# A two-layer graph convolution with a feed-forward network on one core: second selections moved ahead, one-hots and additions of the first-node matrix alternated over two rounds

## The chip, the core and the metric

The kernel runs on one core of a Trainium2 chip. The metric is the device time of one execution in microseconds (us); lower is better. The core has five engines with instruction streams of their own: TensorE (PE in the profile, PEld for its weight loads), VectorE (DVE), ScalarE (ACT), GpSimd (POOL) and SyncE (SP). They meet at semaphores. A "q" behind an engine's name in a row means its sequencer, which runs register instructions, branches, waits and DMA issues.

## The reference

The input is a graph of 6250 nodes with 256 features and 100,000 weighted edges that are sorted by destination. Cut to what matters:

```python
def _gcn(x, W, b, src, dst, w, n):
    h = x @ W
    agg = jax.ops.segment_sum(w[:, None] * h[src], dst, num_segments=n)
    return agg + b
...
h = _gcn(f1, W1, b1, src, dst, values, N)            # f1: layer-normed x
x = _leaky(jnp.concatenate([h, root1], axis=1))
x = _leaky(_gcn(x, W2, b2, src, dst, values, N))
x = _leaky(jnp.concatenate([x, root2], axis=1) @ Wl + bl)
...
# then x + x', layer norm, and a feed-forward network (256 -> 1024 -> 256, gelu)
# whose rows are scaled by a router's weight for the best half of the nodes
```

The costly part is the segment sum, once for each of two layers: for every edge a row of 256 numbers is fetched by its source and added, weighted, to its destination.

## The kernel before

**Edges and windows.** Nodes stand in 49 windows of 128, edges in 784 tiles of 128. Four tiles make a group and three groups (q = 0, 1, 2) a round. Each layer goes through 52 rounds of 12 tiles, from the last destinations to the first. POOL gathers each tile's 128 source rows from HBM into a ring of six groups with one indirect DMA (line 466); before it refills a group it waits for `group_used`. DVE writes for each tile a 128x128 selection `S` (line 1254: edge weight where the destination matches, else zero), and PE multiplies selection by rows and sums four tiles in PSUM (line 757, `sums`, two passes a tile). DVE then adds the sum to the window's accumulator (line 1262, `add_last`). The sums use two PSUM banks in turn: sum i waits until the addition of sum i-2 is made (`acc_step`), and the addition called `add_last(i)` adds sum i-1, so it runs one sum behind.

**Second selections.** Where a group's four tiles reach into a second window, the same rows are summed again with a second selection `S_more` (DVE line 1358 shifts the destinations, then four instructions of line 1254; PE waits for `more_ready`). In DVE's `edge_round` (line 1332) a group goes: `add_last`, the selection `S` for the group after next (`select_ahead`), then `S_more` if there is one, then other work, then the addition of the first sum.

**Work between the groups.** In layer 0 a finished window goes through ACT (line 563, `stage`), PE (turned, line 888), PE `second_layer` (lines 900 and 903), PE `h_step0` (line 912), ACT (line 589, `yT`) and DVE `z_step0` (line 1244, `zT`), one window a round, with `z_step0` in group 0, the turn and `second_layer` behind group 1 and `h_step0` behind group 2. In layer 1 DVE normalises, and PE runs the feed-forward network (lines 954, 956, 967) between the groups; there DVE's `add_block` (line 1271) adds a dense block that PE makes first in the round (line 824).

**The first-node matrix.** The 160 tiles with the lowest destinations are not gathered. In rounds 1 to 40 of layer 0 they are built into a matrix, four tiles a round: DVE makes two one-hots for each (lines 1302 and 1303, `hot_tiles`, in group 0), PE multiplies them (line 790, `build_tiles`, behind group 1), and DVE adds the four products to the matrix (line 1317, `add_tiles`, at the end of group 2 of the same round). In rounds 41 to 50 the matrix meets the rows of layer 0 in ten chunks: DVE copies (line 1323, group 0), PE multiplies (line 805, `dense_chunk`, behind group 1), DVE adds (line 1330, `add_chunk`, end of group 2).

Each engine does its work in the order in which it is written; there is no planner. PE's order in a round of layer 0 is: sum 0, sum 1 (and a second sum where there is one), matrix products, turn, `second_layer`, sum 2, `h_step0`.

## Time and profile before

| | |
|---|---|
| runs, us | 2123.78, 2128.65, 2131.58 (median 2128.65) |
| the profiled execution, us | 2138.75 (span 2137.0) |
| PE busy | 1692.0 us, 79% |
| DVE busy | 1182.9 us, 55% |
| POOL busy | 1210.5 us, 57% |
| ACT busy | 372.2 us, 17% |
| chain that ended last, share | PE 46%, DVE 21%, issue 16%, DVE's sequencer 15% |
| granted TensorE clock, mean | 0.92 |

The shares are averages over stages. Layer 0 runs from 70 to 906 us (matrix products until 755, chunks from there), layer 1 from 956 to 2042. So the profile is read by stage. A busy PE is not a PE at its peak, and register work of a sequencer is not counted as busy.

### The profile page before, as it was taken

How to read it: one execution, taken by the hardware profiler on the slowest of the kernel's cores; microseconds unless marked ns; L12 is line 12 of the kernel's file. 1: busy time of each engine (PE TensorE's matmuls, PEld its weight loads, DVE VectorE, ACT ScalarE, POOL GpSimd, SP SyncE). 2: the span in 40 equal slices, each digit the busy share in tenths (PEclk: the TensorE clock that was granted, in tenths of full speed). 3: DMA queues.
4: the chain of work that ended last, by engine and by line, in shares of the span. 5: the costliest groups of instructions: out<-in, count | busy, mean ns of one | idle time of the engine just before them, and what ended most of it. 6: DMA issues, size and time to landing. Idle time of an engine off the chain costs nothing.

```text
span 2137.0 us, 40077 instructions
## 1 busy us (share of the span) xinstructions
PE 1692.0 (79%) x7053; PEld 1347.3 (63%) x7054; DVE 1182.9 (55%) x4251; ACT 372.2 (17%) x930; POOL 1210.5 (57%) x1280
## 2 busy tenths in 40 slices
PE   1467777777878798977788878887888888888888
PEld 1355566566666677855566666666776676766666
DVE  8666566655666644535445454444555555444557
ACT  5400011110111111110111212211221122122231
POOL 4566667766777777747744545444554555555300
PEclk9898899988999899979899999988999999999987
DMA  8533333333333375474422323222232333223203
GB/s 253 166 91 93 88 102 104 104 93 93 111 113 113 111 264 149 146 227 120 120 75 76 94 76 91 76 69 72 80 96 77 90 100 89 84 85 88 67 1 120
DMA packets 120804, 227.96 MB, mean 107 GB/s; under 512 B 25944, under 2 KB 79640, under 8 KB 120126
## 3 DMA queue, kind: packets, MB, share of 16 engines
q0 software_dynamic: 59808, 163.13, 26.4%
q1 hardware_dynamic: 49548, 54.19, 7.9%
q10 hardware_dynamic: 11410, 10.26, 1.5%
q14 instruction: 30, 0.25, 0.0%
q8 instruction: 8, 0.13, 0.0%
HBM read 201.30 MB, written 26.19 MB: 106 GB/s over the span
## 4 chain that ended last, share of the span: by engine, by line
PE 46%; DVE 21%; issue 16%; DVEq 15%; ACT 1%; DMA 1%; ACTq 0%; POOL 0%
PE ps_agg L757 18%; PE ps_dn L956 9%; PE ps_up L967 7%; DVE S L1254 4%; DVEq L1311 2%; DVEq L1335 2%; PE ps_up L805 2%; DVE S_more L1254 2%; PE ps_agg L824 2%; DVEq L1254 2%; PE ps_o L1000 2%; PE ps_dn L954 2%; DVE acc L1262 2%; DVEq L1356 1%; DVE acc L1271 1%
## 5 line engine op out<-in xcount | busy, mean ns | idle before, releaser
L466 POOL DMA_INDIRECT ring<-conv_rows,idx x612 | 585.9, 957 | 477.9 <-DVEq L1348 324.5
L466 POOL DMA_INDIRECT ring<-normed_rows,idx x600 | 577.7, 963 | 262.0 <-issue 166.2
L757 PE MATMUL ps_agg<-ring,S 128*128 (+1 forms) x2496 | 606.8, 389 | 123.8 <-DVEq L1422 43.0
L757 PEld LDWEIGHTS ps_agg<-ring,S 128*128 128x128 f32 x2496 | 474.0, 194 | 212.3 <-issue 150.3
L1262 DVE TENSOR_TENSOR acc<-acc,ps_agg x406 | 170.7, 421 | 536.4 <-PE ps_agg L757 397.0
L757 PE MATMUL ps_agg<-ring,S_more 128*128 (+1 forms) x736 | 258.3, 512 | 254.9 <-DVE S_more L1254 129.2
L757 PEld LDWEIGHTS ps_agg<-ring,S_more 128*128 128x128 f32 x736 | 178.9, 254 | 321.0 <-issue 289.7
L1254 DVE TENSOR_SCALAR S<-iota,dstc,wc 128x128 f32<-128x128 int16 x1264 | 353.2, 364 | 3.8 <-issue 3.8
L956 PE MATMUL ps_dn<-fw2s,hT 128*128 128x256 f32 x848 | 222.4, 419 | 0.0
L956 PEld LDWEIGHTS ps_dn<-fw2s,hT 128*128 128x128 f32 x848 | 172.2, 209 | 45.1 <-issue 20.6
L967 PE MATMUL ps_up<-xnT,fw1s 128*128 128x256 f32 x800 | 188.2, 389 | 7.5 <-ACT hT L609 7.5
L967 PEld LDWEIGHTS ps_up<-xnT,fw1s 128*128 128x128 f32 x800 | 154.8, 196 | 30.9 <-ACT hT L609 9.5
L1271 DVE TENSOR_TENSOR acc<-acc,ps_agg 128x512 f32<-128x512 f32 x52 | 35.7, 687 | 168.3 <-PE ps_agg L824 168.3
L563 ACT ACTIVATE stage<-acc 128x256 f32 (+1 forms) x98 | 40.8, 416 | 491.3 <-DVEq L1355 485.4
L1254 DVE TENSOR_SCALAR S_more<-iota,dmore,wc 128x128 f32<-128x128 int16 x368 | 104.5, 360 | 11.8 <-DVE dmore L1358 3.2
L1317 DVE TENSOR_TENSOR xs<-xs,ps_up 128x245 f32 x160 | 65.8, 411 | 58.9 <-DVE xs L1317 29.0
L573 ACT ACTIVATE xnT<-ps_t 128x256 f32<-128x256 f32 x49 | 18.8, 384 | 426.3 <-PE ps_t L888 426.3
L790 PE MATMUL ps_up<-hT 128*128 128x245 f32 x320 | 79.8, 394 | 11.9 <-DVE hT L1303 11.9
L609 ACT ACTIVATE hT<-ps_up,fb1c 128x256 f32<-128x256 f32 (+1 forms) x212 | 81.7, 469 | 41.5 <-PE ps_up L967 41.5
L790 PEld LDWEIGHTS ps_up<-hT 128*128 128x128 f32 x320 | 66.1, 209 | 24.4 <-issue 15.6
L645 ACT ACTIVATE xn<-rows,norm 128x256 f32<-128x256 f32 x48 | 28.8, 600 | 300.4 <-DVE norm L1570 300.4
L1303 DVE TENSOR_SCALAR hT<-iota,keys,wc 128x245 f32<-128x245 int16 x160 | 67.8, 424 | 0.0
(270 smaller groups left out, 1511.6 us busy)
## 6 DMA issues: line engine op xcount, KB each, us to landing
ring<-conv_rows,idx POOLq DMA_INDIRECT x612
ring<-normed_rows,idx POOLq DMA_INDIRECT x600
blocks<-first_matrix SPq DMA_DIRECT2D x52, 128.0 KB
blocks<-conv_rows SPq DMA_DIRECT2D x52, 128.0 KB
first_matrix<-xs SPq DMA_DIRECT2D x5, 1280.0 KB, 13.4
conv_rows<-rows ACTq DMA_DIRECT2D x49, 128.0 KB
blocks<-normed_rows SPq DMA_DIRECT2D x9, 640.0 KB
xs<-in_x SPq DMA_DIRECT2D x6, 640.0 KB, 14.6
```

Source lines behind the costliest of these rows:

```text
L466: pool.indirect_dma_start(out=ring[:, slot * TG + t, :], out_offset=None, in_=rows_of, in_offset=bass.IndirectOffsetOnAxis(ap=at, axis=0)) ...
L609: last = nc.scalar.activation(hT[:, b * HB + c, 0:tokens], ps_up[:, c, 0:tokens], ACT.Gelu_apprx_tanh, bias=fb1c[:, b * HB + c:b * HB + c ...
L757: last = nc.tensor.matmul(to, select[:, t, :], moving, start=(t == 0), stop=(t == TG - 1))
L790: last = nc.tensor.matmul(up_banks[:, t // 2, t % 2 * KEYS:(t % 2 + 1) * KEYS], src_hot[:, t, :], key_hot[:, t, :], start=True, stop=True)
L805: last = nc.tensor.matmul(to[:, m * D:(m + 1) * D], chunk_a[:, k, m * P:(m + 1) * P], flat(blocks[:, ds(row, 1), :]), start=(k == 0), stop ...
L956: last = nc.tensor.matmul(ps_dn[:, 0:D], hT[:, c, window * P:(window + 1) * P], fw2s[:, c, :], start=False, stop=(c == HC - 1))
L967: last = nc.tensor.matmul(ps_up[:, c, 0:tokens], fw1s[:, k, (b * HB + c) * P:(b * HB + c + 1) * P], of[:, k, :], start=(k == 0), stop=(k = ...
L1254: last = V.tensor_scalar(to[:, t, :], iota[:, 0:P], at, wc[:, ds(column, 1)], ALU.is_equal, ALU.mult)
L1262: V.tensor_tensor(to, to, flat(ps_agg[:, ds((i + 1) & 1, 1), 0:D]), op=ALU.add).then_inc(acc_step[l], 1)
L1271: V.tensor_tensor(first_acc, first_acc, flat(ps_agg[:, ds((i + 1) & 1, 1), :]), op=ALU.add).then_inc(acc_step[1], 1)
L1303: last = V.tensor_scalar(key_hot[:, t, :], iota[:, 0:KEYS], keys[:, ds(at, 1)], wc[:, ds(at, 1)], ALU.is_equal, ALU.mult)
L1317: V.tensor_tensor(to, to, of, op=ALU.add).then_inc(build_added, 1)
```

## The change

DVE makes `S_more` straight behind the first addition of the group, ahead of `select_ahead`, in both layers. The one-hots are no longer made in one block and their products added in another: groups 0 and 1 each have two tiles, and for each tile the one-hots of this round alternate with the addition of the last round's product (`hot_tile`, `add_tile`). PE's products move from behind group 1 to behind group 2, ahead of `h_step0`. The matrix takes one round more, 1 to 41: round 1 makes one-hots alone, round 41 additions alone. The chunk's copy moves to group 1, its products behind group 2, its addition to group 0 of the next round, straight behind the first addition; the waits on `dense_added` move with it. `z_step0` stands ahead of the matrix work in group 0. The diff, cut to its core:

```diff
@@ -369,7 +369,7 @@
 
             for j in range(2):
                 load_chunk(j)
-            sp.wait_ge(build_added, NM + BPER + 1)
+            sp.wait_ge(build_added, NM + 2 * BPER + 1)
             for i in range(PIECES):
                 w0, w1 = i * NX // PIECES, (i + 1) * NX // PIECES
                 sp.dma_start(a_dram[:, w0:w1, :], xs[:, w0:w1, :]).then_inc(matrix_stored, 16)
@@ -784,7 +784,7 @@
 
             def build_tiles(it):
 
-                pe.wait_ge(build_added, it * BPER + 1)
+                pe.wait_ge(build_added, it * BPER + (BPER + 1))
                 pe.wait_ge(build_ready, it)
                 for t in range(BPER):
                     last = nc.tensor.matmul(up_banks[:, t // 2, t % 2 * KEYS:(t % 2 + 1) * KEYS], src_hot[:, t, :], key_hot[:, t, :], start=True, stop=True)
@@ -838,7 +838,7 @@
                     dense_block(it)
                 for q in range(QG):
                     edge_group(l, it, q)
-                    if l == 0 and q == 1 and matrix_work:
+                    if l == 0 and q == QG - 1 and matrix_work:
                         first_nodes(it)
                     for piece in steps[q] if steps else ():
                         piece(s)
@@ -915,7 +915,7 @@
 
             for s in (t_done[0], h_done, o_done[0], mm_done[0]):
                 pe.sem_inc(s, 1)
-            for s, n in ((build_added, BPER + 1), (chunk_copied, B_IT), (dense_done, B_IT), (dense_added, B_IT + 2), (chunk_loaded[0], (B_IT - 1) * 8 + 1), (chunk_loaded[1], (B_IT - 1) * 8 + 1)):
+            for s, n in ((build_added, 2 * BPER + 1), (build_done, 1), (chunk_copied, B_IT), (dense_done, B_IT), (dense_added, B_IT + 2), (chunk_loaded[0], (B_IT - 1) * 8 + 1), (chunk_loaded[1], (B_IT - 1) * 8 + 1)):
                 pe.sem_inc(s, n)
             rounds(0, ((), (turn_step0,), (h_step0,)), NW - 1, first_root_term)
             second_layer(NW - 1)
@@ -1295,41 +1295,58 @@
 
             MATRIX_LINKS = 2
 
-            def hot_tiles(it):
-
-                for t in range(BPER):
-                    at = within(dve.snap(it * BPER + (t - BPER)), NM - 1)
-                    V.tensor_scalar(src_hot[:, t, :], iota[:, 0:P], src_low[:, ds(at, 1)], None, ALU.is_equal)
-                    last = V.tensor_scalar(key_hot[:, t, :], iota[:, 0:KEYS], keys[:, ds(at, 1)], wc[:, ds(at, 1)], ALU.is_equal, ALU.mult)
-                last.then_inc(build_ready, 1)
-
-            def add_tiles(it):
-
-                dve.wait_ge(matrix_cleared, len(XCH))
-                for t in range(BPER):
-                    at = within(dve.snap(it * BPER + (t - BPER)), NM - 1)
-                    base = within(dve.value_load(base_row[0:1, ds(at, 1)]), MSPAN - SPAN)
-                    to = matrix[:, :, ds(base, SPAN)]
-                    if t == 0:
-                        dve.wait_ge(build_done, it)
-                    dve.wait_ge(build_added, it * BPER + (t + 1))
-                    of = up_banks[:, t // 2, t % 2 * KEYS:(t % 2 + 1) * KEYS].rearrange("p (r a) -> p a r", a=NW)
-                    V.tensor_tensor(to, to, of, op=ALU.add).then_inc(build_added, 1)
+            def hot_tile(it, t):
+
+                at = within(dve.snap(it * BPER + (t - BPER)), NM - 1)
+                if t == 0:
+                    dve.wait_ge(build_done, it)
+                V.tensor_scalar(src_hot[:, t, :], iota[:, 0:P], src_low[:, ds(at, 1)], None, ALU.is_equal)
+                last = V.tensor_scalar(key_hot[:, t, :], iota[:, 0:KEYS], keys[:, ds(at, 1)], wc[:, ds(at, 1)], ALU.is_equal, ALU.mult)
+                if t == BPER - 1:
+                    last.then_inc(build_ready, 1)
+
+            def add_tile(it, t):
+
+                at = within(dve.snap(it * BPER + (t - 2 * BPER)), NM - 1)
+                base = within(dve.value_load(base_row[0:1, ds(at, 1)]), MSPAN - SPAN)
+                to = matrix[:, :, ds(base, SPAN)]
+                of = up_banks[:, t // 2, t % 2 * KEYS:(t % 2 + 1) * KEYS].rearrange("p (r a) -> p a r", a=NW)
+                dve.wait_ge(build_done, it)
+                dve.wait_ge(build_added, it * BPER + (t + 1))
+                V.tensor_tensor(to, to, of, op=ALU.add).then_inc(build_added, 1)
 
             def copy_chunk(it):
 
                 a0 = within(dve.snap(it * -CHUNK + (NW + 1 - CHUNK + B_IT * CHUNK)), NW + 1 - CHUNK)
-                dve.wait_ge(build_added, NM + BPER + 1)
+                dve.wait_ge(build_added, NM + 2 * BPER + 1)
                 V.tensor_copy(chunk_a, xs[:, ds(a0, CHUNK), :]).then_inc(chunk_copied, 1)
 
             def add_chunk(it, done):
 
-                of = up_banks[:, ds(within(dve.snap((it + B_IT) & 1), 1), 1), :].rearrange("p b n -> p (b n)")
-                dve.wait_ge(dense_done, it + 1)
+                of = up_banks[:, ds(within(dve.snap(it & 1), 1), 1), :].rearrange("p b n -> p (b n)")
+                dve.wait_ge(dense_done, it)
                 dve.wait_ge(acc_step[0], done)
                 V.tensor_tensor(first_acc, first_acc, of, op=ALU.add).then_inc(dense_added, 1)
 
-            def edge_round(l, it, steps, matrix_work=True):
+            def matrix_tiles(it, q, adds):
+
+                pair = range(q * BPER // 2, (q + 1) * BPER // 2)
+                with dve.If(it < B_IT):
+                    now = within(dve.snap(it), B_IT - 1, 1)
+                    for t in pair:
+                        hot_tile(now, t)
+                        if adds:
+                            add_tile(now, t)
+                if adds:
+                    with dve.Else():
+                        with dve.If(it < B_IT + 1):
+                            for t in pair:
+                                add_tile(within(dve.snap(it), B_IT, B_IT), t)
+                        if q == 1:
+                            with dve.If(it < M_IT):
+                                copy_chunk(within(dve.snap(it), M_IT - 1, B_IT))
+
+            def edge_round(l, it, steps, matrix=None):
 
                 for q in range(QG):
                     v = within(dve.value_load(wtab[0:1, ds(it * -QG + (GOFF + (NIT - 1) * QG + q), 1)]), 1 << SBITS)
@@ -1342,33 +1359,36 @@
                     if l == 1 and q == 0:
                         add_last(l, p0 - 1)
                     else:
-                        if q == 0:
+                        if l == 0 and q == 1:
                             dve.wait_ge(dense_added, it + 2)
                         add_last(l, p0)
                     dve.sem_inc(group_used[l], 1)
+                    dve.reg_mov(pend, slot)
+                    if matrix == "adds" and q == 0:
+                        with dve.If(it > B_IT):
+                            add_chunk(it, p0 + 2)
+                    with dve.If(e0 < e1):
+
+                        V.tensor_scalar(dmore[:, :], dstc[:, ds(tile, TG)], float(P), None, ALU.add).then_inc(shifted[l], 1)
+                        dve.wait_ge(shifted[l], e0 + 1)
+                        select(more_ready[l], S_more[:, :, :], dmore, tile)
+
                     select_ahead(l, it, q)
                     if l == 1 and q == 0:
                         add_block(p0)
-                    dve.reg_mov(pend, slot)
                     if steps and q == 0:
+                        if l == 0:
+                            dve.wait_ge(dense_added, it + 2)
                         dve.wait_ge(acc_step[l], p0 + 2)
                         dve.sem_inc(window_ready[l], 1)
-                    with dve.If(e0 < e1):
-
-                        V.tensor_scalar(dmore[:, :], dstc[:, ds(tile, TG)], float(P), None, ALU.add).then_inc(shifted[l], 1)
-                        dve.wait_ge(shifted[l], e0 + 1)
-                        select(more_ready[l], S_more[:, :, :], dmore, tile)
-
-                    if l == 0 and q == 0 and matrix_work:
-                        with dve.If(it < B_IT):
-                            hot_tiles(within(dve.snap(it), B_IT - 1, 1))
-                        with dve.Else():
-                            with dve.If(it < M_IT):
-                                copy_chunk(within(dve.snap(it), M_IT - 1, B_IT))
                     if steps:
                         steps[q]()
+                    if matrix and q < 2:
+                        matrix_tiles(it, q, matrix == "adds")
                     dve.reg_mov(extras, e1)
                     with dve.If(e0 < e1):
+                        if l == 0 and q == 0:
+                            dve.wait_ge(dense_added, it + 2)
                         add_last(l, p0 + 1)
                         dve.reg_mov(pend, slot - 1)
                         with dve.If(e0 + 1 < e1):
@@ -1381,12 +1401,6 @@
                                 select(more_ready[l], S_more[:, :, :], dmore, tile)
                                 add_last(l, i)
                                 dve.reg_mov(pend, lower_slot)
-                    if l == 0 and q == QG - 1 and matrix_work:
-                        with dve.If(it < B_IT):
-                            add_tiles(within(dve.snap(it), B_IT - 1, 1))
-                        with dve.Else():
-                            with dve.If(it < M_IT):
-                                add_chunk(within(dve.snap(it), M_IT - 1, B_IT), within(dve.snap(e1 + it * PER[l] + (QG + 1)), MOST))
 
             def rare_edges(l):
 
@@ -1426,16 +1440,20 @@
                 d = within(dve.snap(first), NIT, NIT - NW + 1)
                 if l == 0:
                     with dve.Fori(0, 1) as it:
-                        edge_round(l, it, None, False)
+                        edge_round(l, it, None)
                     row_factors(1, [row_sums(1, q) for q in range(2, QG)][-1])
                     matrix_tables()
-                with dve.Fori(1 - l, d) as it:
-                    edge_round(l, it, None)
+                    dve.wait_ge(matrix_cleared, len(XCH))
+                    with dve.Fori(1, 2) as it:
+                        edge_round(l, it, None, "hot")
+                matrix = None if l else "adds"
+                with dve.Fori(2 - 2 * l, d) as it:
+                    edge_round(l, it, None, matrix)
                 ahead_of_steps()
                 with dve.If(d < NIT):
                     with dve.Fori(d, NIT) as it:
                         s = within(dve.snap(step), NIT)
-                        edge_round(l, it, [lambda piece=piece: piece(s) for piece in steps])
+                        edge_round(l, it, [lambda piece=piece: piece(s) for piece in steps], matrix)
                         dve.reg_mov(step, s + 1)
                 with dve.Else():
                     rare_edges(l)
```

## Rows read from the trace of the kernel before

**Rows 1.** Layer 1: length, then busy us (count): PE, PEld, DVE, ACT, POOL; then clock.
```profile
1060.00:2042.00 982.00, 829.86 (x3451) 663.00 (x3451) 492.66 (x1884) 203.22 (x541) 502.49 (x526) 0.94 0.28 82
```

**Rows 2.** Groups by line, window 97:755: busy us, mean ns, idle before, its releasers.
```profile
L466 POOL DMA_INDIRECT ring<-normed_rows,idx x474 | 454.6, 959 | 206.6 <-issue 129.6 <-DVEq L1348 77.0
...
L757 PE MATMUL ps_agg<-ring,S_more 128*128 x320 | 114.6, 521 | 119.1 <-DVE acc L1262 76.5 <-DVE S_more L1254 42.6
```

**Rows 3.** Who waited, window 97:755: us in total, times, longest.
```profile
POOL ring L466 <- issue: 129.6, 425, 0.5
...
POOL ring L466 <- DVEq L1348: 77.0, 49, 3.8
```

**Rows 4.** Timeline, layer 0, second sum in group 1: start us, us, engine; [idle before].
```profile
406.21 0.42 DVE L1262 TENSOR_TENSOR acc<-acc,ps_agg  x1 [0.28 <-issue]
...
407.57 0.41 DVE L1358 TENSOR_SCALAR dmore<-dstc 128x4 f32 x1
408.11 1.21 DVE L1254 TENSOR_SCALAR S_more<-iota,dmore,wc 128x128 f32<-128x128 int16 x4
...
409.15 0.42 DVE L1262 TENSOR_TENSOR acc<-acc,ps_agg  x1
...
409.77 3.39 PE L757 MATMUL ps_agg<-ring,S_more 128*128 x8 [4.78 <-DVE acc L1262]
...
413.01 1.82 PE L790 MATMUL ps_up<-hT 128*128 128x245 f32 x8
413.49 0.42 DVE L1262 TENSOR_TENSOR acc<-acc,ps_agg  x1 [3.92 <-PE ps_agg L757]
```

**Rows 5.** Timeline, the end of that round: last sum, `h_step0`, `yT`.
```profile
416.57 1.89 PE L757 MATMUL ps_agg<-ring,S 128*128 x8
...
418.30 1.05 PE L912 MATMUL ps_h<-xnT,W1s 128*128 128x128 f32 x8
...
419.39 0.63 ACT L589 ACTIVATE yT<-ps_h,b1c 128x128 f32<-128x128 f32 x2 [2.15 <-PE ps_h L912]
```

**Rows 6.** Timeline, one-hots, a gather beside them, additions to the matrix.
```profile
403.36 0.28 DVE L1302 TENSOR_SCALAR hT<-iota,routed 128x128 f32<-128x128 int16 x1 [0.30 <-issue]
...
404.42 1.06 POOL L466 DMA_INDIRECT ring<-normed_rows,idx  x1 [0.30 <-issue]
...
405.10 0.50 DVE L1303 TENSOR_SCALAR hT<-iota,keys,wc 128x245 f32<-128x245 int16 x1
405.52 0.40 DVE L1244 SCALAR_TENSOR_TENSOR zT<-yT 128x256 f32<-128x256 f32 x1
...
416.59 0.42 DVE L1317 TENSOR_TENSOR xs<-xs,ps_up 128x245 f32 x1 [0.24 <-DVE xs L1317]
```

**Rows 7.** Timeline, chunks of layer 0: a second sum, a chunk's products.
```profile
776.74 2.69 PE L757 MATMUL ps_agg<-ring,S_more 128*128 x8 [2.54 <-DVE acc L1262]
...
792.94 4.55 PE L805 MATMUL ps_up<-blocks,hT 128*128 x20 [0.23 <-issue]
```

**Rows 8.** Second sums of layer 1 by line, window 1060:2042.
```profile
L757 PE MATMUL ps_agg<-ring,S_more 128*128 x296 | 104.5, 514 | 108.4 <-DVE S_more L1254 81.5 <-DVE acc L1262 26.9
```

**Rows 9.** Timeline, layer 1, a round with a second sum in group 1.
```profile
1414.63 1.11 DVE L1254 TENSOR_SCALAR S<-iota,dstc,wc 128x128 f32<-128x128 int16 x4
...
1415.95 1.11 DVE L1254 TENSOR_SCALAR S_more<-iota,dmore,wc 128x128 f32<-128x128 int16 x4
...
1417.52 3.78 PE L757 MATMUL ps_agg<-ring,S_more 128*128 x8 [3.75 <-DVE S_more L1254]
...
1420.56 0.42 DVE L1262 TENSOR_TENSOR acc<-acc,ps_agg  x1 [0.30 <-issue]
```

**Rows 10.** Timeline, layer 1, a round with a second sum in group 0.
```profile
1511.55 0.69 DVE L1271 TENSOR_TENSOR acc<-acc,ps_agg 128x512 f32<-128x512 f32 x1 [3.97 <-PE ps_agg L824]
...
1513.13 1.12 DVE L1254 TENSOR_SCALAR S_more<-iota,dmore,wc 128x128 f32<-128x128 int16 x4
...
1514.75 1.99 PE L757 MATMUL ps_agg<-ring,S_more 128*128 x8 [1.83 <-DVE S_more L1254]
```

More of the change, by code:

```diff
@@ L1348, in edge_round @@
                     dve.sem_inc(group_used[l], 1)
-                    select_ahead(l, it, q)
-                    if l == 1 and q == 0:
-                        add_block(p0)
                     dve.reg_mov(pend, slot)
-                    if steps and q == 0:
-                        dve.wait_ge(acc_step[l], p0 + 2)
-                        dve.sem_inc(window_ready[l], 1)
+                    if matrix == "adds" and q == 0:
+                        with dve.If(it > B_IT):
+                            add_chunk(it, p0 + 2)
                     with dve.If(e0 < e1):
```

6 lines of the change are left out of this document (added).

## The prediction

> **What bounds the kernel now.** I read three views by stage. The groups by line give what PE and POOL wait for, the timeline shows one round of each kind, and the waits show whose release POOL needs.
>
> *Layer 0, matrix rounds.* From 97 to 755 us POOL issued 474 gathers, 39.5 rounds of 12, so a round takes 658 / 39.5 = 16.7 us [rows 2]. POOL alone could go faster: a gather takes 0.959 us and the pause behind it 129.6 / 425 = 0.305 us, so 12 gathers cost 15.2 us [rows 2, 3]. The rest is waiting for `group_used`, 77.0 us over 49 waits; less the ordinary pause, 77.0 - 49 x 0.305 = 62 us [rows 3]. So POOL is the floor, 62 us down, and DVE with PE are above it. Rows 4 show why: PE sits idle for 4.78 us until `S_more` is written, sums at half speed (3.39 us, where 1.89 is the time of the same eight passes in rows 5), and DVE, with its additions in order behind, waits 3.92 us for that sum. It is a hand-over with only one side at work. There are 40 second sums in these 40 rounds (x320 at eight passes) with 119.1 us of PE idle ahead of them [rows 2]. By the timeline 17 rounds have one in group 1 (about 18 us long), 8 in group 0 and 5 in group 2 (about 14.8), 5 in groups 0 and 2 (17 to 19), and 5 none (13.4).
>
> *Chunks.* 151 us from 755 to 906 for ten rounds is 15.1 a round: POOL's pace already.
>
> *Layer 1.* PE is busy 830 of 982 us, POOL 502, DVE 493 [rows 1], so what PE loses is lost. It idles 108.4 us ahead of 37 second sums, and these took 104.5 us where 37 x 1.99 = 74 would do [rows 8, 10].
>
> **The change, part by part.**
>
> *1. `S_more` ahead of `select_ahead`, layer 1.* In group 1 the order is now four selections from 1414.63, four second selections from 1415.95 to 1417.06, PE at 1417.52 [rows 9]. The exchange takes the selections out of the way: 1.11 us earlier. PE's idle time falls from 3.75 to about 2.65. The selections made ahead serve the group after next, and the normalising work behind them stands where it stood. There are 16 such rounds with PE idle about 3.7: 16 x 1.1 = 18 us. In group 0 DVE waits 3.97 us for the dense block's products ahead of `add_block` [rows 10]; the second selection (ready 2.0 us after `add_block` ends, 1514.25 against 1512.24) now fits into that wait, PE goes from its first sum into its second, and up to 1.83 us of idle vanish: 12 x 1.5 = 18 us. In group 2, nine sums with idle times of 1.2 to 4.1: 9 x 1.0 = 9. Direct gain 45 us, between 38 (where a part ends in another wait) and 49.
>
> *2. The clock in layer 1.* Behind 3.75 us of idle PE ran the sum at the lower of its two levels (1.2 against 2.4 GHz; 3.78 us), behind 1.83 at the upper (1.99) [rows 9, 10]. In between stands 2.54, a sum of 2.69 us [rows 7]. So 2.65 is in the range where either happens. The second sums lose 104.5 - 74 = 30 us [rows 8]; the operations behind them, slow too, are not in that row, and I estimate as much again from the first operations behind the sums in the timeline. Of 58 us I take 0.4: 23 us; the bounds are 0 and 55.
>
> Layer 1: 45 + 23 = 68 us, from 38 to 100.
>
> *3. The same in layer 0, and the alternation.* I lay out a steady round with a second sum in group 1, from `zT` to the next `zT`, as the waits now run. `zT` 0.40 [rows 6]. Two tiles of one-hots and additions: four tiles of one-hots take 2.24 us (403.36 to 405.60), an addition 0.41 and a 0.24 wait for the one before it that the one-hots now cover [rows 6]: 2 x (0.56 + 0.5) = 2.1. The group's head 0.5 (0.28 idle and registers, rows 4). Addition to `S_more` ready: it is 3.11 now (406.21 to 409.32); without the selections between, 2.0. To PE 0.45, second sum 1.99. PE's way to its last sum: 413.16 to 416.57 less the products' 1.82 is 1.6. Last sum to `yT` written, 416.57 to 420.02: 3.45, plus 1.82 for the products, which now stand ahead of `h_step0` [rows 4, 5]. Sum: 0.4 + 2.1 + 0.5 + 2.0 + 0.45 + 2.0 + 1.6 + 5.3 = 14.4, some 15 with semaphores. This is below POOL's 15.2. While PE makes the second sum, DVE has the selections ahead (1.11) and two tiles (2.1): the 3.92 wait goes. PE's idle ahead of the sum shrinks from 4.78 by 1.1 (selections) and 1.8 (products moved from behind the sums to ahead of them): about 2, so the clock stays up.
>
> What it costs: the products' 1.82 are put ahead of `h_step0` and so ahead of `yT` and `zT`, on which DVE waits with both tiles, the next addition and the next `S_more` queued behind it. That is a new wait. With the second sum in group 2 the path runs `zT`, tiles, group 1 (1.5 and 2.4), addition, `S_more`, sum, products, `h_step0`, `yT`: 15.6 to 16 against 14.8, so these ten rounds lose about 1 us each. Group 0 alone and none stay near 14.5 and 13. The mean is 15.0 to 15.3, POOL's pace. Of 62 us waiting I leave 12 (the first twelve rounds and 18 to 25 run in a row above 15.2, where the ring's six groups give no cover): 50 us gained, between 25 (clock falls stay, 17 rounds at 16.7 instead of 18.2) and 62.
>
> A gather beside the one-hots takes 1.06 instead of 0.96 [rows 6]. The one-hots now stand in two places, so at worst two gathers a round are slowed: 40 x 0.1 = 4 us, inside these bounds. The Trainium skill (GPSIMD Engine Reference, Specifications) says that GpSimd's SBUF interfaces are shared with VectorE and contend with some of its instructions; since the number of one-hots is unchanged, the sum by that rule would be 0 instead of up to 4.
>
> *4. Chunks.* The 4.55 us of products [rows 7] go ahead of `h_step0`, and the addition waits for them in the next group 0. PE's order is full there: its sums, turn, products and `h_step0` are the same work, 13.5 to 16.4 a round, mean 14.6, hidden by POOL's 15.1. I take 0. If that cover were gone (POOL ahead), it is up to 1 us a round, 10 in all, either way.
>
> *5. Nothing else.* One more conditional a round (0.30 idle ahead of the one-hots covers two, rows 6), one more round of the matrix, and the store of the matrix half a round later, which layer 1 needs 150 us afterwards: 0, within 5.
>
> **Sum.** 50 + 68 = 118 us. Against the profiled execution: 2138.75 - 118 = 2020.75. The median of the runs is 10.1 below that execution, so the forecast is 2010.6, say **2011**.
>
> **Rivals.**
>
> *A. Half of it.* PE's 2.65 us of idle in layer 1 still drop its clock (for it: the 2.69 us sum behind 2.54, rows 7), and the new wait at `zT` takes what it can: 25 + 40 = 65 us, 2064.
>
> *B. All of it.* Falls of the clock vanish and POOL never waits: 62 + 100 = 162, 1967. For it: every sum behind 1.8 ran at full speed. Against it: the long rows of group 1 sums.
>
> *C. Slower: the products hold up `yT` at half clock.* If second sum, last sum, products and `h_step0` all ran at the lower level, the path of 15 would grow by 1.99 + 1.89 + 1.82 + 1.05 = 6.75. It decides from one extra us a round on (17.7 against 16.7 now), where layer 0 eats layer 1's 40. With half of it, 18.4: 40 x 1.7 = +68, less 40: 2157. Against it: PE's idle ahead of these would have to stay above 3 us.
>
> *D. The change doesn't do what it says.* The profile names the addition at 409.15 as what ended PE's wait [rows 4]. If the second sum needed that addition, which now stands behind two tiles, it would start 6 us behind the first addition instead of 3.56: 17 x 2.4 = 41 us lost in layer 0, layer 1's 40 gained, 2128. Against it: in layer 1 the sum started at 1417.52, three us ahead of that addition at 1420.56, and 0.46 behind the end of `S_more`; in layer 0 it is 0.45 behind it [rows 4, 9]. So the second selection is the releaser.
>
> **How the numbers follow.** Forecast 0.62, A 0.20, B 0.10, C 0.05, D 0.03. The range of 8 in 10 runs from B's value to A's with some margin: 1967 to 2068. About 0.5% (11 us) is what a measurement of this kernel can tell from no change. Faster: forecast, A and B, 0.92; same: D, 0.03; slower: C, 0.05.
>
> **What would show it.** Layer 0: PE idle ahead of second sums in group 1 near 2 us, the sums near 2.0, POOL's waits for `group_used` below 20 us, DVE idle ahead of `zT` about 1 us. Layer 1: 2.65 us ahead of the sum in group 1 and almost none in group 0, with fewer sums over 3 us. Wrong if `zT` waits over 3 us, if POOL's waits stay above 40, or if a first sum (not a second) becomes late.

## The result, and the profile after

The changed kernel takes **2047.92 us** in the median (2042.35 to 2062.06, ten runs), the kernel before 2132.56 beside it: ratio 0.9614, 95% interval 0.9586 to 0.9641. The forecast was 2011 with a range of 1967 to 2068: faster, in the range, but 37 us too good. The profiled execution took 2045.61 us (span 2043.8), 93 us less than that of before.

The page of the kernel after: busy time of each engine, then two groups of instructions (busy us, mean ns; idle before, releaser).
```profile
PE 1648.1 (81%) x7053; PEld 1319.7 (65%) x7054; DVE 1196.7 (59%) x4251; ACT 371.6 (18%) x930; POOL 1204.6 (59%) x1280
...
L1262 DVE TENSOR_TENSOR acc<-acc,ps_agg x406 | 170.8, 421 | 423.4 <-PE ps_agg L757 211.0
...
L757 PE MATMUL ps_agg<-ring,S_more 128*128 (+1 forms) x736 | 236.8, 478 | 181.1 <-DVE S_more L1254 178.1
```
The releaser of the second sums is `S_more` nearly everywhere (178.1 of 181.1 us); the addition at L1262, named in [rows 2, 4], has all but gone.

**By stage.** A stage starts at the first selection made ahead in group 0 of its round. Profiled executions, us:

| stage | before | after | forecast |
|---|---|---|---|
| layer 0, round 0 | 19.0 | 31.6 | no change |
| layer 0, rounds 1 to 40 | 666.5 | 643.8 | -50 |
| rounds 41 to 50 (chunks) | 151.1 | 149.6 | 0 |
| layer 1, rounds 0 to 6 | 102.1 | 92.9 | not counted |
| layer 1, rounds 7 to 50 | 964.2 | 897.1 | -68 |
| layer 1, round 51 to the end | 114.3 | 108.9 | not counted |

Layer 1 gave what was forecast and a little more; layer 0 gave half, and lost half of that again in one round.

Layer 1, window view, the same rounds as in [rows 1]: length, busy us of PE, PEld, DVE, ACT, POOL, then the granted clock.
```profile
1039.00:1954.00 915.00, 801.79 (x3454) 647.36 (x3452) 507.34 (x1886) 204.23 (x545) 502.84 (x530) 0.97 0.31 89
```
982 became 915 us; the clock rose from 0.94 to 0.97, so PE's busy time fell by 28 us for the same work. The second sums in that window (to be held against [rows 8]), and POOL in layer 0 up to 710 us (against [rows 2, 3]):
```profile
L466 POOL DMA_INDIRECT ring<-normed_rows,idx x450 | 430.4, 956 | 195.2 <-issue 125.2 <-DVEq L1365 70.0
...
L757 PE MATMUL ps_agg<-ring,S_more 128*128 x296 | 94.1, 474 | 63.0 <-DVE S_more L1254 63.0
...
POOL ring L466 <- DVEq L1365: 70.0, 40, 17.3
```
PE's idle time ahead of layer 1's second sums went from 108.4 to 63.0 us. POOL still waits 70.0 us for `group_used` (L1365), where below 20 was forecast. One of these waits, 17.3 us, belongs to round 0 (102.45 below); the other 39 take 52.7 us.

The timeline of the kernel after, in four places: round 0 of layer 0, a round with a second sum in group 1, one in group 2, and layer 1.
```profile
89.56 11.60 ACT L545 ACTIVATE xs<-vrow 128x2816 f32<-128x2816 f32 x9
...
90.32 3.65 PE L757 MATMUL ps_agg<-ring,S 128*128 x8 [12.84 <-ACT ring L532]
...
102.14 0.42 DVE L1262 TENSOR_TENSOR acc<-acc,ps_agg  x1 [17.08 <-ACT xs L545]
102.45 0.94 POOL L466 DMA_INDIRECT ring<-normed_rows,idx  x1 [17.31 <-DVEq L1365]
...
102.94 3.78 PE L757 MATMUL ps_agg<-ring,S 128*128 x8 [8.97 <-DVE acc L1262]
...
449.56 0.42 DVE L1262 TENSOR_TENSOR acc<-acc,ps_agg  x1 [1.19 <-issue]
...
450.53 1.11 DVE L1254 TENSOR_SCALAR S_more<-iota,dmore,wc 128x128 f32<-128x128 int16 x4
...
452.10 3.67 PE L757 MATMUL ps_agg<-ring,S_more 128*128 x8 [3.68 <-DVE S_more L1254]
...
457.50 1.89 PE L757 MATMUL ps_agg<-ring,S 128*128 x8
...
459.23 1.82 PE L790 MATMUL ps_up<-hT 128*128 128x245 f32 x8
...
460.89 1.05 PE L912 MATMUL ps_h<-xnT,W1s 128*128 128x128 f32 x8
...
461.98 0.63 ACT L589 ACTIVATE yT<-ps_h,b1c 128x128 f32<-128x128 f32 x2 [3.81 <-PE ps_h L912]
...
463.00 0.43 DVE L1244 SCALAR_TENSOR_TENSOR zT<-yT 128x256 f32<-128x256 f32 x1 [1.09 <-ACT yT L589]
...
568.04 3.67 PE L757 MATMUL ps_agg<-ring,S_more 128*128 x8 [2.90 <-DVE S_more L1254]
...
1229.82 1.03 PE L824 MATMUL ps_agg<-blocks 128*128 128x256 f32 x4
...
1231.19 0.69 DVE L1271 TENSOR_TENSOR acc<-acc,ps_agg 128x512 f32<-128x512 f32 x1 [2.27 <-PE ps_agg L824]
...
1232.40 1.89 PE L757 MATMUL ps_agg<-ring,S_more 128*128 x8
...
1297.22 2.44 PE L757 MATMUL ps_agg<-ring,S_more 128*128 x8 [2.61 <-DVE S_more L1254]
...
1319.04 3.67 PE L757 MATMUL ps_agg<-ring,S_more 128*128 x8 [2.61 <-DVE S_more L1254]
```
Four things are to be seen. *Round 0:* VectorE stands 17.08 us until ScalarE's nine clears of `xs` (the matrix) are done; GpSimd (17.31) and TensorE (8.97) stand behind it. The change moves the wait on `matrix_cleared` from the end of round 1 to the front of it. *Group 1 of layer 0:* TensorE still waits 3.68 us and the sum still takes 3.67; at the round's end `zT` waits 1.09 us for `yT`, which now comes behind the products (459.23) and `h_step0` (460.89). *Group 2 (568.04):* 2.90 us of idle and a slow sum, where before there was almost no idle. *Layer 1:* in group 0 (1232.40) no idle is left; in group 1 it is 2.61 us, as forecast, and behind the same pause one sum takes 2.44 us and the next 3.67.

### The profile page after: what moved, and what is told of

The parts are those of the page before. It is cut to its first block, busy times and chain, and to the rows that moved or that the text cites. A ratio compares the mean times of both kernels' runs of the same rounds, so it can differ in the third digit from the quotient of the medians.

```text
span 2043.8 us, 40183 instructions
## 1 busy us (share of the span) xinstructions
PE 1648.1 (81%) x7053; PEld 1319.7 (65%) x7054; DVE 1196.7 (59%) x4251; ACT 371.6 (18%) x930; POOL 1204.6 (59%) x1280
## 4 chain that ended last, share of the span: by engine, by line
PE 50%; DVE 19%; issue 15%; DVEq 12%; ACT 2%; DMA 1%; ACTq 0%; POOL 0%
PE ps_agg L757 19%; PE ps_dn L956 9%; PE ps_up L967 7%; DVE S L1254 2%; DVEq L1352 2%; DVE S_more L1254 2%; PE ps_up L790 2%; PE ps_up L805 2%; PE ps_agg L824 2%; PE ps_o L1000 2%; PE ps_dn L954 2%; DVE acc L1271 1%; PE ps_o L903 1%; PE ps_h L912 1%; DVEq L1254 1%
## 5 line engine op out<-in xcount | busy, mean ns | idle before, releaser
L1262 DVE TENSOR_TENSOR acc<-acc,ps_agg x406 | 170.8, 421 | 423.4 <-PE ps_agg L757 211.0
L1254 DVE TENSOR_SCALAR S<-iota,dstc,wc 128x128 f32<-128x128 int16 x1264 | 357.4, 366 | 91.6 <-issue 91.5
L757 PE MATMUL ps_agg<-ring,S_more 128*128 (+1 forms) x736 | 236.8, 478 | 181.1 <-DVE S_more L1254 178.1
L757 PEld LDWEIGHTS ps_agg<-ring,S_more 128*128 128x128 f32 x736 | 167.8, 237 | 237.5 <-issue 209.1
L956 PE MATMUL ps_dn<-fw2s,hT 128*128 128x256 f32 x848 | 206.6, 397 | 0.0
L956 PEld LDWEIGHTS ps_dn<-fw2s,hT 128*128 128x128 f32 x848 | 161.2, 196 | 38.8 <-issue 18.5
L1254 DVE TENSOR_SCALAR S_more<-iota,dmore,wc 128x128 f32<-128x128 int16 x368 | 104.5, 363 | 10.2
L589 ACT ACTIVATE yT<-ps_h,b1c 128x128 f32<-128x128 f32 x98 | 30.7, 364 | 291.6 <-PE ps_h L912 291.0
## 6 DMA issues: line engine op xcount, KB each, us to landing
xs<-in_x SPq DMA_DIRECT2D x6, 640.0 KB, 15.2
```

The lines of the kernel that those rows point to most:

```text
L757: last = nc.tensor.matmul(to, select[:, t, :], moving, start=(t == 0), stop=(t == TG - 1))
L956: last = nc.tensor.matmul(ps_dn[:, 0:D], hT[:, c, window * P:(window + 1) * P], fw2s[:, c, :], start=False, stop=(c == HC - 1))
L1254: last = V.tensor_scalar(to[:, t, :], iota[:, 0:P], at, wc[:, ds(column, 1)], ALU.is_equal, ALU.mult)
L1262: V.tensor_tensor(to, to, flat(ps_agg[:, ds((i + 1) & 1, 1), 0:D]), op=ALU.add).then_inc(acc_step[l], 1)
```

## The experiments

The stages of the profiled executions, us (layer 1: round 0 to the start of round 51):

| kernel | round 0 | 1 to 7 | 8 to 40 | 41 to 50 | layer 1 |
|---|---|---|---|---|---|
| before | 19.0 | 127.4 | 539.1 | 151.1 | 1066.3 |
| after | 31.6 | 111.7 | 532.1 | 149.6 | 990.0 |
| 1 clears late | 17.3 | 121.2 | 533.3 | 149.7 | 987.0 |
| 2 products last | 33.4 | 115.2 | 516.9 | 153.3 | 994.8 |
| 3 selections alone | 17.5 | 121.9 | 519.5 | 146.4 | 979.7 |
| 4 alternation alone | 34.8 | 120.9 | 565.0 | 149.5 | 1027.8 |
| 5 both repairs | 15.4 | 118.8 | 522.5 | 153.4 | 987.6 |
| 6 products third | 17.5 | 133.0 | 611.8 | 143.2 | 983.2 |
| 7 after, filled | 33.3 | 109.6 | 510.1 | 145.5 | 965.5 |
| 8 selections, filled | 17.1 | 120.9 | 513.5 | 147.7 | 962.0 |
| 9 repairs, filled | 17.1 | 114.2 | 503.9 | 147.2 | 964.6 |
| 10 half the filler | 17.1 | 114.6 | 506.2 | 150.4 | 960.7 |

Layer 1 has nearly the same order of work in kernels after, 1, 2, 3, 5 and 6, and takes 980 to 995 us: differences below 15 us there are not read as effects.

**1. The wait for the clears behind round 1.**
```diff
-                    dve.wait_ge(matrix_cleared, len(XCH))
                     with dve.Fori(1, 2) as it:
                         edge_round(l, it, None, "hot")
+                    dve.wait_ge(matrix_cleared, len(XCH))
```


> The kernel after, with VectorE's wait for the nine clears of the matrix put behind round 1 instead of ahead of it. Theory (the wait ahead of round 1 is what made round 0 of layer 0 12.6 us longer, 31.60 instead of 18.97 us; the clears end at 102 us, and with the wait behind it round 1 is over only at about 107 us): round 0 comes back to 19 to 21 us, nobody waits at the new place, and the whole is 8 to 13 us shorter than the kernel after, 2035 to 2040 us. Rival (the rounds behind are paced by GpSimd's gathers, which used the pause to run ahead): round 0 is shorter, but rounds 2 to 8 are longer by as much, and the whole stays within 3 us of 2048.

Measured 2036.85 us, ratio 0.9557 (0.9538 to 0.9576). Round 0 is back at 17.3 us, so the wait is the cause of its length. But rounds 1 to 7 take 9.5 of the 14.3 us back. The rival's reason for that does not hold: GpSimd made no gather in the pause (17.31 us idle). What the pause had covered is another wait: TensorE waits for ScalarE, which scales rows of the ring (L532), for 12.84 us in the kernel after (until 90.32) and for 12.52 here. With the pause gone, VectorE meets that wait in round 1:
```profile
87.81 0.42 DVE L1262 TENSOR_TENSOR acc<-acc,ps_agg  x1 [0.92 <-DVE keys L1294]
...
96.26 0.42 DVE L1262 TENSOR_TENSOR acc<-acc,ps_agg  x1 [5.25 <-PE ps_agg L757]
```
These 5.3 us are the first part of the 9.5. The rest lies in rounds 2 to 7, and its cause is open; the granted clock of rounds 1 to 7 is 0.84 here and 0.92 in the kernel after. The two spans differ by 7.1 us, the medians by 11.

**2. The products behind `h_step0`.**
```diff
-                    if l == 0 and q == QG - 1 and matrix_work:
-                        first_nodes(it)
                     for piece in steps[q] if steps else ():
                         piece(s)
+                    if l == 0 and q == QG - 1 and matrix_work:
+                        first_nodes(it)
```


> The kernel after, with TensorE's matrix products of a round behind h_step0 instead of ahead of it; all else as it is. Theory (zT at the head of group 1 waits 1.1 us for yT, yT for h_step0, and h_step0 stands behind eight products of 1.82 us): zT's wait goes, the second selection of group 1 is ready about 1 us sooner, TensorE's idle time ahead of the second sum falls from 3.7 to 2.0 to 2.7 us, some of these sums take 1.99 instead of 3.6 us, and the rounds with a second sum in group 1 (11 of rounds 8 to 40) take 15.2 to 16.2 instead of 17.0 us: 9 to 25 us off the whole, 2023 to 2039 us. Rival (the idle time is VectorE's own work from the head of the group to the selection, or GpSimd's gathers at about 15 us a round take over): these rounds stay at 16.8 us or more, and the whole within 4 us of 2048.

Measured 2043.31 us, ratio 0.9595 (0.9579 to 0.9611), within the interval of the kernel after. Its timeline, one round:
```profile
400.88 0.42 DVE L1262 TENSOR_TENSOR acc<-acc,ps_agg  x1 [1.19 <-PE ps_agg L757]
...
403.42 3.05 PE L757 MATMUL ps_agg<-ring,S_more 128*128 x8 [2.62 <-DVE S_more L1254]
...
410.51 1.06 PE L912 MATMUL ps_h<-xnT,W1s 128*128 128x128 f32 x8
...
411.40 1.83 PE L790 MATMUL ps_up<-hT 128*128 128x245 f32 x8
411.60 0.62 ACT L589 ACTIVATE yT<-ps_h,b1c 128x128 f32<-128x128 f32 x2 [2.15 <-PE ps_h L912]
...
413.26 0.42 DVE L1244 SCALAR_TENSOR_TENSOR zT<-yT 128x256 f32<-128x256 f32 x1
```
The wait of `zT` is gone and the idle time is 2.62 instead of 3.68 us, as the theory said. So it is in 7 of the 13 sums in group 1 of rounds 8 to 40 (2.57 to 2.64 us); the others wait 3.7 to 5.6 us, and the mean falls only from 4.08 to 3.47. Rounds 19 to 24 took 15.2 to 17.6 instead of 17.0 us: 9 of the 13 sums were still slow (12 in the kernel after). Rounds 8 to 40 are 15 us shorter; rounds 0 to 7 (5 us), the chunks (4) and layer 1 (5) take nearly all of it back in this execution. The step is shown in these rounds; its worth in the whole, 4.6 us, is below the 9 us that the theory wanted at least, and within the uncertainty.

**3. The second selections alone** (the kernel before, with this one edit).
```diff
                     dve.sem_inc(group_used[l], 1)
+                    with dve.If(e0 < e1):
+                        ... dmore, select(more_ready[l], S_more[:, :, :], dmore, tile)
                     select_ahead(l, it, q)
                     ...
-                    with dve.If(e0 < e1):
-                        ... dmore, select(more_ready[l], S_more[:, :, :], dmore, tile)
```


> The kernel before, with the second selections alone moved straight behind the addition in both layers; matrix one-hots, additions and products stay as before, and so does the wait for the clears. Theory (layer 1's 76 us and the 5 us behind it are all from this edit, and in layer 0 each of some 28 second sums in groups 1 and 2 gains about 1 us by it, while the two-round alternation brings next to nothing): layer 1 takes 990 us as in the kernel after, layer 0 is 20 to 30 us shorter than before, and the whole is 2132 - 76 - 5 - 25 = 2026 us (2020 to 2033), under the kernel after. Rival (layer 0's 23 us in rounds 1 to 40 come from the alternation, since the additions of the matrix no longer stand behind the third group): layer 0 stays within 8 us of before, and the whole is 2132 - 81 = 2051 us (2043 to 2055).

Measured **2021.65 us**, ratio 0.9509 (0.9482 to 0.9535): 26 us better than the whole change, as the theory said. All of layer 1's gain comes from this edit, and layer 0's rounds 1 to 40 gain 25 us by it; with the alternation they gain 23, and only 12 where the pause of round 0 is taken out (654.5 us in kernel 1). Why the alternation adds nothing can be counted in rounds 8 to 40, from the second sums in the timeline (idle ahead of them + the sums, us):

| second sums in | before | after | selections alone |
|---|---|---|---|
| group 0 (10) | 27.9 + 27.1 | 2.8 + 19.1 | 20.8 + 27.8 |
| group 1 (13) | 63.5 + 46.5 | 53.1 + 45.4 | 48.7 + 40.6 |
| group 2 (7) | 3.9 + 13.7 | 22.7 + 22.1 | 0.2 + 13.5 |

Against the selections alone the whole change gains 27 us in group 0 and loses 9 in group 1 and 31 in group 2. In that kernel the second sum of group 2 follows the first without a gap:
```profile
558.20 1.89 PE L757 MATMUL ps_agg<-ring,S 128*128 x8
559.92 1.89 PE L757 MATMUL ps_agg<-ring,S_more 128*128 x8
```

**4. The alternation alone** (the kernel after, with the second selections directly behind `select_ahead`).
```diff
-                    with dve.If(e0 < e1):
-                        ... dmore, select(more_ready[l], S_more[:, :, :], dmore, tile)
                     select_ahead(l, it, q)
+                    with dve.If(e0 < e1):
+                        ... dmore, select(more_ready[l], S_more[:, :, :], dmore, tile)
                     if l == 1 and q == 0:
                         add_block(p0)
```


> The kernel after, with the second selections put back behind the selection of two groups ahead in both layers; the alternation over two rounds, the products behind the third group and the wait for the clears ahead of round 1 stay. Theory (the alternation brings next to nothing, the earlier wait costs 12.6 us): layer 1 takes 1060 to 1070 us as before, and the whole is 2132 + 12 = 2144 us or more (2138 to 2160). Rival (the alternation brings layer 0's 23 us): layer 1 as before, rounds 1 to 40 of layer 0 about 644 us as in the kernel after, the whole 2048 + 81 = 2129 us (2120 to 2134).

Measured 2135.70 us, ratio 1.0040 (1.0007 to 1.0073): no gain, a small loss. In layer 0 the theory holds (rounds 1 to 40 take 685.9 us against 666.5 before). In layer 1 neither held: 1027.8 us, half of the gain. The edit puts the selection behind `select_ahead`, but it still stands ahead of `add_block` and `window_ready`, which is not its place of before. So the place in group 0 alone, where the selection now falls into the wait for the dense block, brings 38.5 of the 76.3 us: its 12 second sums of rounds 7 to 51 lost all of their 21.6 us of idle, and those of groups 1 and 2 lost 9 us as well, though no selection was moved there. Going ahead of `select_ahead` brings the other 37.8. Window view of that kernel, the rounds of [rows 1]:
```profile
1096.00:2038.00 942.00, 816.03 (x3459) 660.50 (x3458) 496.90 (x1886) 202.96 (x541) 500.48 (x523) 0.95 0.29 85
```

**5. Both repairs in the kernel after** (the diffs of 1 and 2).

> The kernel after with both repairs: the wait for the clears behind round 1, and TensorE's matrix products behind h_step0. Theory (each repair takes away a cost of its own, 11 us and 4.6 us in the medians, and the alternation brings nothing that the second selections alone do not bring): 2048 - 11 - 5 = 2032 us (2026 to 2038), still above the kernel before with the second selections moved alone (2021.65 us). Rival (with the two costs gone the alternation's own gain shows): at or under 2018 us.

Measured 2030.53 us, ratio 0.9556 (0.9503 to 0.9608), as the theory said and not under the selections alone (0.9482 to 0.9535; the intervals overlap). So without the two costs the alternation is at best a draw, as long as nothing else changes.

**6. The products alone behind the third group** (kernel 3, products of rounds up to 40 moved).
```diff
-                    if l == 0 and q == 1 and matrix_work:
-                        first_nodes(it)
+                    if l == 0 and q == 1 and matrix_work:
+                        with pe.If(it > B_IT - 1):
+                            ... dense_chunk
+                    if l == 0 and q == QG - 1 and matrix_work:
+                        with pe.If(it < B_IT):
+                            build_tiles(within(pe.snap(it), B_IT - 1, 1))
```


> The kernel before with the second selections moved (2021.65 us) and, as the only further edit, TensorE's matrix products of rounds up to 40 behind the third group instead of the second; one-hots and additions stay where they were. Theory (behind the second group the products keep TensorE busy while VectorE makes the second selection of group 2; behind the third that cover is gone): TensorE's idle time ahead of the 7 second sums in group 2 of rounds 8 to 40 rises from 0.03 us to 2 us or more, and most of these sums take over 3 us instead of 1.9. VectorE's additions at the end of the round also wait for the products, 1 to 3 us in each of 40 rounds, so the whole is 2060 to 2130 us. Rival (group 2's idle time in the kernel after comes from the one-hots and additions that VectorE got there, not from the place of the products): the idle time ahead of these 7 sums stays under 1 us, whatever the whole does.

Measured 2115.02 us, ratio 0.9929 (0.9895 to 0.9964); the whole is as expected, but the question is not settled by it. The idle time ahead of the second sums of group 2 is 1.15 us in the mean (0.03 without the edit, 3.25 in the kernel after), and one of seven sums is slow: above the rival's bound and below the theory's. The place of the products explains a part; the two tiles of one-hots and additions that VectorE got in group 1, ahead of group 2's addition, are the likely rest, which is not shown.

**7. Filling TensorE's pause in the kernel after.** The result is unchanged, since the second sum overwrites what the filler writes.
```diff
                 with pe.If(e0 < e1):
+                    if ((0, 8, 8), (0, 8, 8))[l][q]:
+                        j = within(pe.snap(e0 + it * PER[l] + (i + 1)), MOST)
+                        pe.wait_ge(acc_step[l], j + 1)
+                        for _ in range(((0, 8, 8), (0, 8, 8))[l][q]):
+                            nc.tensor.matmul(flat(ps_agg[:, ds(j & 1, 1), 0:P]), ident[:, :], ident[:, :], start=True, stop=True)
```


> The kernel after, with eight 128x128 matmuls of the identity by itself ahead of the second sums of groups 1 and 2 in both layers, in TensorE's idle time, behind the wait for the addition and ahead of the wait for the selection; they write the bank that the second sum overwrites. They change no result and lengthen no path, since TensorE waits there anyway. Theory (the second sums of 3.2 to 3.7 us are eight matmuls at the lower clock, and the idle time of 2.5 to 4 us ahead of them is what brings the clock down): most of them take 1.99 us; layer 1's rounds 7 to 51 are 10 to 22 us shorter (51.0 + 20.5 us of such sums, 25 at 1.99 would be 49.8), layer 0's rounds 8 to 40 up to 28 us (67.5 against 20 x 1.99 = 39.8), and the whole is 2010 to 2035 us. Rival (the sums are long for another reason, or the clock falls whatever TensorE does there): they stay at 3 us and more, and the whole is 2044 us or more.

Measured **1999.10 us**, ratio 0.9385 (0.9350 to 0.9421): 49 us from work that computes nothing. Layer 1 in the window view, its second sums by line, and one group 1 in its timeline (the filler is L784):
```profile
1020.00:1907.00 887.00, 817.58 (x3851) 674.38 (x3849) 508.10 (x1888) 204.42 (x546) 500.87 (x528) 1.00 0.31 91
```
```profile
L757 PE MATMUL ps_agg<-ring,S_more 128*128 x296 | 71.5, 384 | 0.0
```
```profile
1289.34 1.99 PE L757 MATMUL ps_agg<-ring,S 128*128 x8 [0.80 <-issue]
...
1292.06 2.05 PE L784 MATMUL ps_agg<-ident 128*128 128x128 f32 x16 [0.73 <-DVE acc L1267]
...
1293.94 1.98 PE L757 MATMUL ps_agg<-ring,S_more 128*128 x8
```
The granted clock of that stage is 1.00 instead of 0.97, the 37 second sums take 71.5 us instead of 94.1 and [rows 8] 104.5. The stage is 28 us shorter than in the kernel after. The filler itself takes 51.1 us of PE's busy time there; without it that time fell from 801.8 to 766.5 us, so by 35.3, of which the second sums are 22.6. The other 12.7 lie in TensorE's other operations of the stage. In layer 0, rounds 8 to 40, the slow second sums fall from 17 to 4 and 22 us are gained. The theory holds; layer 1 and the whole gained more than its upper end.

**8. The same filler in kernel 3** (eight matmuls in layer 0's groups 0 and 1, in layer 1's groups 1 and 2).

> The kernel before with the second selections moved alone (2021.65 us), and the same eight filling matmuls ahead of the second sums: in layer 0 of groups 0 and 1, in layer 1 of groups 1 and 2. Theory (as for the filler in the kernel after): at most 8 + 15 us of layer 0's rounds 8 to 40 and 16 us of layer 1 come back, and the whole is 1985 to 2010 us, the shortest of all. Rival: no second sum gets shorter, 2018 us or more.

Measured 1997.12 us, ratio 0.9372 (0.9337 to 0.9406), 24.5 us under kernel 3, with no slow sum in layer 1's rounds 7 to 51 and 3 in layer 0's rounds 8 to 40.

**9. Both repairs and the filler.**

> The kernel after with both repairs (2030.53 us) and the eight filling matmuls in groups 1 and 2. Theory (repairs and filler take away different losses in part: the pause of round 0 and zT's wait on one side, the clock on the other): under both the filled kernel after (1999.1 us) and the filled kernel with the second selections alone (1997.12 us), 1980 to 1994 us. Rival (the rounds of layer 0 are bound by something else once the sums are at full clock, GpSimd's gathers at 15 us a round): 1995 us or more.

Measured **1982.03 us** (1981.41 to 1982.79), ratio 0.9301 (0.9275 to 0.9327), as the theory said: under all others, though not to be told from the next. The six rounds 19 to 24, which took 17.0 us in the kernel after, take 15.2 to 15.4, and POOL's waits (up to 703 us) shrink to:
```profile
POOL ring L466 <- issue: 135.2, 443, 0.4
...
POOL ring L466 <- DVEq L1370: 25.1, 27, 3.7
```
25.1 us over 27 waits against 52.7 over 39 (without round 0): the floor that the prediction named, 15.2 us a round for twelve gathers, is reached in these rounds. Here the alternation pays in the whole, by 15 us: rounds 1 to 40 take 618.1 us, in the filled kernel without it (experiment 8) 634.4. With the filler but without the repairs (experiment 7) it did not.

**10. Four filling matmuls instead of eight.**

> The same with four filling matmuls instead of eight. One theory (what counts is that TensorE has some work in the pause; less filler is less in the way): 1975 to 1990 us, and all second sums of layer 1 at 1.99 us. The other (the pause that is left, about 1 us longer, still brings the clock down in part of the sums): 5 to 20 us longer than with eight, and some of the 25 second sums of layer 1's groups 1 and 2 over 2.2 us.

Measured 1983.56 us, ratio 0.9306 (0.9277 to 0.9334), the same. In layer 1 all 25 sums stay at full clock; in layer 0 8 of 20 in groups 1 and 2 are slow again (2 of 20 with eight), such as this one in its timeline:
```profile
535.54 1.21 PE L784 MATMUL ps_agg<-ident 128*128 128x128 f32 x8 [2.48 <-DVE acc L1267]
...
537.50 3.78 PE L757 MATMUL ps_agg<-ring,S_more 128*128 x8 [0.74 <-DVE S_more L1259]
```
So each theory was right in one layer, and the losses in layer 0 cost little in the whole: 2.3 us in rounds 8 to 40.

## Why the prediction was right, and where it was wrong

**Step 1 (layer 1, 45 us): right.** From rounds 7 to 51 the idle time ahead of the second sums fell by 21.6 us in group 0 (18 forecast), 17.4 in group 1 (18) and 6.4 in group 2 (9): 45.4 us.

**Step 2 (the clock, 23 us): right.** The stage gained 67.1 us, so 21.7 beyond the idle time. 14 of 16 sums in group 1 were still slow, but with lower loss, 51.0 instead of 58.1 us, and less behind them: of the 28 us by which PE's busy time fell, the second sums are 10.4. That the size fits is partly luck: the share of 0.4 was a choice that the rows did not decide. Rival A had this as its reason, and the filled kernel shows that another 28 us lay there. What the step left out are the rounds ahead of and behind it: 9.2 us in rounds 0 to 6, 5.4 from round 51 on.

**Step 3 (layer 0, 50 us): mis-sized; measured 22.7.** And 9.5 of these come in rounds 1 to 7 with the pause of round 0; without the pause rounds 1 to 40 gained 12.0 (experiment 1). The step that failed is "about 2, so the clock stays up" for PE's idle time in group 1. Held against the layout of 14.4 us, the row at 449.56 and those around it give: one-hots and additions 2.1 (2.1), the group's head 1.19 (0.5), selection ready 2.1 behind the addition's start (2.0), to PE 0.46 (0.45), second sum 3.67 (1.99), PE's way to its last sum 1.7 (1.6), last sum to `yT` 5.1 (5.3), `yT` to `zT` 0.4 (none): with `zT` itself 17.0 in all, and the slow sum is the largest part of the difference. The idle time was worked out by subtracting from the old one, 1.1 for the selections and 1.8 for the products. The 1.1 came (4.78 to 3.68); of the 1.8 nothing did. Here are `h_step0` and TensorE's next sums in the timeline of the kernel before (the next addition of group 1 is the row at 406.21 in [rows 4]):
```profile
400.48 1.05 PE L912 MATMUL ps_h<-xnT,W1s 128*128 128x128 f32 x8
...
401.37 3.62 PE L757 MATMUL ps_agg<-ring,S 128*128 x16
```
And in that of the kernel after, with that addition:
```profile
409.82 1.05 PE L912 MATMUL ps_h<-xnT,W1s 128*128 128x128 f32 x8
...
410.71 3.67 PE L757 MATMUL ps_agg<-ring,S 128*128 x16
...
415.52 0.42 DVE L1262 TENSOR_TENSOR acc<-acc,ps_agg  x1 [1.19 <-issue]
```
The addition comes 5.7 us behind the start of `h_step0` in both, and TensorE's next sums 0.9 us behind it in both. So the products, moved ahead of `h_step0`, hold up VectorE as much as TensorE: `zT`'s new wait, which the same paragraph names, was not put ahead of the next second selection. It belongs there: the selection stands behind `zT`, two tiles, the head and an addition. Experiment 2 took that wait away and got 2.62 us of idle in half of these sums; experiment 9 took the slow clock away as well and got the forecast 15.2 us a round. The cost in group 2 was named, as 1 us in each of ten rounds for the longer path; the seven sums there in rounds 8 to 40 cost 27 us more of idle and slow sum than before, because there, too, most sums (5 of 7) are slow behind the new idle time. Two of the signs that the prediction had given for being wrong came: POOL's waits stayed above 40 us (52.7 without round 0), and first sums became late. This is their row in the groups by line of the kernel before, 97 to 755 us:
```profile
L757 PE MATMUL ps_agg<-ring,S 128*128 x952 | 231.6, 390 | 21.0 <-DVE acc L1262 16.8 <-issue 3.3 <-DMA ring<-normed_rows,idx 0.9
```
And of the kernel after, 97 to 710 us:
```profile
L757 PE MATMUL ps_agg<-ring,S 128*128 x896 | 220.2, 394 | 45.5 <-DVE acc L1262 41.3 <-issue 3.3 <-DVE S L1254 0.4
```
Of the 41.3 us, 9.0 are the pause of round 0; 14 are first sums of group 2, which did not wait for an addition before.

On the gathers: 450 of them took 956 ns in the mean, against 959 [rows 2], so the up to 4 us for one-hots in two places did not come. The Trainium skill (GPSIMD Engine Reference, Specifications) says that GpSimd shares its SBUF interfaces with VectorE and contends there with some of its instructions. By the unchanged number of one-hots the cost would be 0, and the trace agrees with that, 959 and 956 ns; it does not show which instructions contend.

**Step 4 (chunks, 0): right**, 151.1 to 149.6 us.

**Step 5 ("Nothing else"): wrong.** It overlooked that the diff also moves the wait on `matrix_cleared`, from the additions of round 1 to the front of that round. VectorE's whole queue stands behind it, for 17.08 us. Round 0 became 12.6 us longer; by experiment 1 some 5 us of this are left after round 7, and the whole differs by 7 (spans) to 11 us (medians). The conditionals were put at nothing, too: the head of group 1 takes 1.19 us in which VectorE waits for no other engine (449.56; its branches and register loads fall there), against 0.28 before [rows 4].

**The rivals.** C and D did not come: `S_more` is the releaser of the second sums. The argument against C, that a pause would have to stay above 3 us, does not hold by itself: sums of 3.67 us stand behind pauses of 2.61 and 2.90 us. A (2064) was off by 16 us, the forecast by 37. A's first reason held, its second (what `zT`'s wait takes) too, though its price for layer 1 was too low.

**The sum.** In the profiled executions: 118 forecast, 93 measured. Layer 0 gave 27 less than forecast, round 0 cost 13, and the uncounted rounds at both ends of layer 1 gave 15 back. So 25 of the 37 us are the change; 10 more were taken off because the profiled execution of before lay above its median, and that of after lay 2 below its own.

## What to carry to other kernels

A step that hands work from one engine to another belongs straight behind the work that it depends on; here this alone gave 5%, and a third of it came from a wait that had room for it. When a layout shows a new wait, put it into every chain of the next round before subtracting idle times, and read each line of a diff that moves a wait as an edit of its own: name what is queued behind it. Where TensorE pauses regularly and the sums behind the pause show the lower clock, matmuls that write what the next sum overwrites are worth trying where the pause itself stays: here they brought 24 to 49 us.

## What the runs showed of the hardware that was not expected

Some 2 us of matmuls without use, put into a pause of 2.6 us, brought the granted clock of layer 1 from 0.97 to 1.00 and the stage from 915 to 887 us, although PE was already busy for 802 of 915 us. A pause of 2.61 us was followed once by a sum of 2.44 us and 22 us later by one of 3.67: rows of the same shape do not tell which. Nor does the length of the pause alone: one of 3.75 us was followed by a sum at full clock:
```profile
600.67 1.99 PE L757 MATMUL ps_agg<-ring,S_more 128*128 x8 [3.75 <-DVE S_more L1254]
```
And a pause of 17 us in round 0 cost less than its length, in part because it covered a wait that is there without it: the rounds behind it took 9.5 of 14.3 us back.
